# Gated delta: the output part of a head quad placed in the next quad's inverse, one square root per quad

## What was changed

The last five steps of a quad's output (scaling, transposing, copying out with the norm weight, projecting, adding to x) are done between the steps of the next quad's inverse; the last quad's stand behind the loop. VectorE multiplies `o` by the gate straight from the PSUM bank into a buffer of its own, ScalarE squares from the bank, and one square root and one reciprocal serve all four sequences. The query's norm factor is no longer multiplied in; it enters the epsilon under the root. `mix(3)` has a bank of its own. The next group's layer norm moves from quad 0 to quad 1. The new buffers lie where the weights of sublayer 12 were loaded, so those are now loaded after the weights of sublayer 11, at the start of the memory sublayer.

```diff
-    Z_BANK, O_BANK, T_BANK, G_BANK = (4, 5, 3, 4), (6, 7, 5, 7), (4, 6), (5, 6)
+    Z_BANK, O_BANK, X_BANK = (4, 3, 5, 4), (6, 7, 3, 5), (6, 7, 6, 3)
...
-            dve.tensor_scalar(rq[:, e, :, :], rsd[:, e, :, 0:H], float(P) ** -0.5, None, ALU.mult).then_inc(
-                s.factors_ready, 1)
+            dve.scalar_tensor_tensor(eq[:, e, :, :], sd[:, e, :, 0:H], LN_EPS * P, sd[:, e, :, 0:H], ALU.mult,
+                                     ALU.mult).then_inc(s.factors_ready, 1)
...
                     def decays():
                         if quad:
-                            pe.wait_ge(s.oT_ready, n4)
-                            pe.wait_ge(s.o_taken, n4)
+                            pe.wait_ge(s.z_copied, n4)
+                            pe.wait_ge(s.o_gated, n4)
...
                     def y_halves():
                         pe.wait_ge(s.up_ready, (quad + 1) * 3)
-                        pe.wait_ge(s.gate_done, n4 + GB)
+                        pe.wait_ge(s.m_ready, n4 + GB)
                         pe.wait_ge(s.v_ready, n4 + GB)
+                        if quad:
+                            pe.wait_ge(s.x_done, n4 - 1)
...
                     def mix(j):
                         pe.wait_ge(s.z_copied, n4 + j + 1)
-                        if j == 3:
-                            pe.wait_ge(s.o_taken, n4 + 2)
...
-                    y(2), gate(0, 1), x(2), gate(1, 0), gate(1, 1), turn_v()
-                    y(3), tile(3, 0), x(3), tile(3, 1), gate(2, 0)
-                    y(4), gate(2, 1), x(4), gate(3, 0), gate(3, 1)
-                    y_pairs(), tile(4, 0), x_pairs(), tile(4, 1), tile(5, 0)
-                    y_halves(), tile(5, 1), pe_squares(pe, quad, 0), x_halves(), pe_squares(pe, quad, 1)
+                    y(2), gate(0, 1), x(2), turn_v()
+                    if quad:
+                        turn_out(quad - 1, 0)
+                    gate(1, 0), gate(1, 1)
+                    y(3), tile(3, 0), x(3), tile(3, 1)
+                    if quad:
+                        project(quad - 1, 0), turn_out(quad - 1, 1)
+                    y(4), gate(2, 0), x(4), gate(2, 1)
+                    if quad:
+                        project(quad - 1, 1), turn_out(quad - 1, 2)
+                    y_pairs(), tile(4, 0), x_pairs(), tile(4, 1)
+                    if quad:
+                        project(quad - 1, 2), turn_out(quad - 1, 3)
+                    y_halves(), tile(5, 0)
+                    if quad:
+                        project(quad - 1, 3)
+                    x_halves(), tile(5, 1), gate(3, 0), gate(3, 1), pe_squares(pe, quad, 0), pe_squares(pe, quad, 1)
                     z(0), z(1), z(2), pe_squares(pe, quad, 2), z(3)
                     mix(0), mix(1), pe_squares(pe, quad, 3), mix(2), mix(3), pe_squares(pe, quad, 4)
-                    turn_out(0), turn_out(1), project(0), turn_out(2), project(1), turn_out(3), project(2), project(3)
+                turn_out(3, 0), turn_out(3, 1), project(3, 0), turn_out(3, 2), project(3, 1), turn_out(3, 3)
+                project(3, 2), project(3, 3)
...
+                    def gated(j):
+                        dve.wait_ge(s.o_squared, n4 + j + 1)
+                        dve.wait_ge(s.gate_done, n4 + j + 1)
+                        dve.tensor_tensor(O[:, j, :], bank[O_BANK[j]][:, :], sg[:, j, :], ALU.mult).then_inc(s.o_gated, 1)
...
                     update(4), invert(4), conv(2)
-                    cross(1), cross(0), conv(3)
-                    whole(0), whole(1), conv(4)
-                    take(0), conv(5), take(1), reduce(0), take(2), scale(0), reduce(1), take(3)
-                    scale(1), reduce(2), scale(2), reduce(3), scale(3)
-                    if quad == 0:
+                    if quad:
+                        scale(quad - 1, 3), add(quad - 1, 0)
+                    cross(1), cross(0)
+                    if quad:
+                        add(quad - 1, 1)
+                    conv(3)
+                    if quad:
+                        add(quad - 1, 2)
+                    whole(0), whole(1)
+                    if quad:
+                        add(quad - 1, 3)
+                    conv(4)
+                    gated(0), reduce(0), conv(5), gated(1), reduce(1), gated(2), reduce(2), gated(3), reduce(3)
+                    dve.wait_ge(s.o_sum, n4 + GB)
+                    dve.scalar_tensor_tensor(osum[:, :, :], osum[:, :, :], 1.0 / P, eq[:, e, :, :], ALU.mult,
+                                             ALU.add).then_inc(s.o_var, 1)
+                    if quad == 1:
                         norm.apply(dve, (g + 1) % GROUPS)
                     dve_factors(dve, quad)
...
-                    z(0), z(1), finish(4), z(2), z(3)
-                    square(0), finish(5), square(1), root(0), square(2), root(1), square(3), root(2)
-                    turned(0), root(3), turned(1)
-                    if quad == 0:
+                    z(0), z(1), z(2), z(3), finish(4)
+                    square(0), square(1), square(2), square(3), finish(5)
+                    act.wait_ge(s.o_var, quad + 1)
+                    act.activation(osd[:, :, :], osum[:, :, :], ACT.Sqrt).then_inc(s.o_sd, 1)
+                    if quad == 1:
                         norm.scalar_sd(act)
                     act_norm_sd(act, quad)
-                    turned(2), turned(3)
+                for j in range(GB):
+                    turned(3, j)
...
         for n in LAYERS_RUN:
-            core.load_weights(nc.sync, {9: 12, 10: 11, 11: -1}.get(n, n + 1))
+            for following in {9: (), 10: (11, 12), 11: ()}.get(n, (n + 1,)):
+                core.load_weights(nc.sync, following)
```

More of the change, by code:

```diff
@@ L1963, in gated_delta @@
             "y_copied", "x_ready", "up_ready", "wide_ready", "cross_ready", "y6_ready", "y6_copied", "x6_ready",
-            "whole_ready", "z_ready", "z_copied", "o_ready", "o_taken", "o_squared", "o_sum", "o_sd", "o_rsd",
-            "o_scaled", "o_gated", "oT_turned", "oT_ready", "out_ready", "x_done")
+            "whole_ready", "z_ready", "z_copied", "o_ready", "o_squared", "o_gated", "o_sum", "o_var", "o_sd",
+            "o_rsd", "o_scaled", "oT_turned", "oT_ready", "out_ready", "x_done")
         norm = Norm(core, stack, s, ahead=True)
@@ L1969, in sb @@
             return stack.enter_context(core.sbuf(name, shape, F32))
-        xnT, xnN = norm.xnT, sb("xnT_next", [P, KC, GT])
+        xnT = norm.xnT
         bg, az, cb = sb("b_gk", [P, GB, 32]), sb("b_gk_abs", [P, GB, 32]), sb("row_bias", [P, GB, 16])
@@ L1977, in gated_delta @@
         sd, rsd = sb("norm_sd", [P, 2, GB, 5]), sb("norm_rsd", [P, 2, GB, 5])
[L1978 to L1986, removed]
+        eq, rkk = sb("q_eps", [P, 2, GB, H]), sb("rkk", [P, 2, GB])
+        free = Views(core.region[0], [("sg", GB * BANK), ("o", GB * BANK), ("oT", 2 * BANK), ("vz", GB * P), ("next", KC * GT)])
+        sg, O, oT, vz = (free.split(n, c) for n, c in (("sg", GB), ("o", GB), ("oT", 2), ("vz", GB)))
+        xnN = free.split("next", KC)
+        M, A = sb("mix_weights", [P, GB, BANK]), sb("aT", [P, GB, BANK])
         Wt, Wc, ic = sb("invT", [P, GB, BANK]), sb("invT_blocks", [P, BANK]), sb("inv_blocks", [P, BANK])
@@ L2058, in pe_tile @@
                     pe.wait_ge(s.pad_ready, n - 1)
-                if c < 2 and p > 0:
-                    pe.wait_ge(s.x_done, GB * p)
                 if xT is xnN:
@@ L2074, in pe_squares @@
                     pe.wait_ge(s.cumT_ready, 1)
+                if p > 0:
+                    pe.wait_ge(s.oT_ready, GB * p)
             for j in range(GB):
@@ L2207, in _, with turn_out, project @@
             def _(pe):
+                def turn_out(quad, j):
+                    n = quad * GB + j
+                    pe.wait_ge(s.o_scaled, n + 1)
+                    if j:
+                        pe.wait_ge(s.oT_ready, n)
+                    elif quad == 2:
+                        pe.wait_ge(s.cumT_ready, 1)
+                    else:
+                        pe.wait_ge(s.ss_sd, quad + 1)
+                    for h in range(H):
+                        o = slice(h * P, (h + 1) * P)
+                        last = pe.transpose(bank[2][:, o], O[:, j, o], ident)
+                    last.then_inc(s.oT_turned, 1)
+                def project(quad, j):
+                    n = quad * GB + j
+                    pe.wait_ge(s.oT_ready, n + 1)
+                    if j == 0:
+                        pe.wait_ge(s.m_ready, quad * GB + GB + (3 if quad < 3 else 0))
+                    if j == 1:
+                        pe.wait_ge(s.v_ready, (min(quad + 1, 3) + 1) * GB)
+                    if j == 2:
+                        pe.wait_ge(s.x_done, n - 1)
+                    if j == 3:
+                        pe.wait_ge(s.y_copied, (min(quad + 1, 3) + 1) * (LM + 1))
+                    for h in range(H):
+                        last = pe.matmul(bank[X_BANK[j]][:, 0:D], oT[:, j % 2, h * P:(h + 1) * P], wo[:, 4 * quad + h, :],
```

(116 more changed lines are left out.)

## The program it belongs to

```python
x = x + _L3_attn_ref(_layernorm(x, axis=-1), ...)
x = x + _L3_xattn_ref(_layernorm(x, axis=-1), ctx_2048, mask_BxS2_bk0)

def _L3_attn_ref(hidden_states, qkv_w, g_w, b_w, gk_w, conv_w, out_norm_w, o_w):
    ...
    def step(Sstate, inp):
        q_t, k_t, v_t, a_t, b_t = inp
        Sstate = Sstate * a_t[..., None, None]
        v_pred = jnp.einsum('bhk,bhkv->bhv', k_t, Sstate)
        delta = (v_t - v_pred) * b_t[..., None]
        Sstate = Sstate + jnp.einsum('bhk,bhv->bhkv', k_t, delta)
        o_t = jnp.einsum('bhk,bhkv->bhv', q_t, Sstate)
        return (Sstate, o_t)
    ...
    g = (x @ g_w.T).reshape(B, S, H, DV)
    o = o * jax.lax.rsqrt(jnp.mean(o * o, axis=-1, keepdims=True) + EPS) * out_norm_w
    o = o * jax.nn.silu(g)
    return o.reshape(B, S, H * DV) @ o_w.T
```

## Where the time went without the edit

| | |
|---|---|
| median of three runs | 4698.97 us |
| the profiled execution's own time | 4682.29 us |
| its span | 4680.1 us |
| TensorE busy | 3747.2 us (80%) |
| VectorE busy | 2746.6 us (59%) |
| ScalarE busy | 1750.3 us (37%) |
| GpSimd busy | 853.1 us (18%) |
| granted TensorE clock, mean | 0.876 |

### Profiler output for the unedited kernel

One profiled execution on the slowest core, in us unless ns is written; L12 is line 12 of the kernel. 1 busy time (PEld: TensorE's weight loads), 2 busy tenths in 40 slices (PEclk: granted clock), 3 DMA queues, 4 the chain that ended last, 5 costly groups with the idle time before them and its releaser, 6 DMA issues. The chain is left out here.

```text
span 4680.1 us, 87071 instructions
## 1 busy us (share of the span) xinstructions
PE 3747.2 (80%) x35812; PEld 2426.2 (52%) x35812; DVE 2746.6 (59%) x5604; ACT 1750.3 (37%) x2978; POOL 853.1 (18%) x789
## 2 busy tenths in 40 slices
PE   7876887786988877579888788788888487978887
PEld 4543445454455444346656656556556354545555
DVE  6776755677244555531566566656556466766754
ACT  4433333343223333222343434334334244444432
POOL 2210000000024343200121111112112032322310
PEclk9986888897988886689899899899898699999988
DMA  1000000001010000100100000000000200000000
GB/s 56 0 31 11 0 12 0 28 4 45 0 55 0 0 27 0 63 0 0 42 2 3 2 3 2 2 3 2 2 3 2 102 1 0 0 0 0 0 0 18
DMA packets 15528, 61.33 MB, mean 13 GB/s; under 512 B 544, under 2 KB 11296, under 8 KB 13600
## 3 DMA queue, kind: packets, MB, share of 16 engines
q1 hardware_dynamic: 15264, 57.37, 3.2%
HBM read 55.27 MB, written 2.10 MB: 12 GB/s over the span
## 5 line engine op out<-in xcount | busy, mean ns | idle before, releaser
L2766 PE MATMUL bank<-l_xnT,weights_odd 128*128 128x512 f32 x512 | 247.9, 632 | 15.8 <-ACT l_qk_heads L2890 8.4
L1531 POOL TENSOR_TENSOR l_q_rotated<-l_q_rotated,l_q_rotation_part 128x512 f32<-128x512 f32 x32 | 40.0, 1272 | 1159.3 <-DVE l_q_rotation_part L1494 1158.7
L2851 POOL TENSOR_TENSOR l_halves_swapped<-l_halves_swapped,constants 128x512 f32<-128x512 f32 x128 | 147.7, 1154 | 388.8 <-ACT l_halves_swapped L2883 388.8
L354 POOL TENSOR_TENSOR l_att_probs<-l_att_probs,l_att_max 128x512 f32<-128x512 f32 x128 | 133.2, 1041 | 399.7 <-DVE l_att_max L326 399.7
L281 PEld LDWEIGHTS bank<-constants,l_att_probs 128*128 128x128 f32 x832 | 96.4, 144 | 180.3 <-ACT l_att_probs L380 85.2
L281 PE MATMUL bank<-constants,l_att_probs 128*128 128x128 f32 x832 | 136.4, 288 | 61.6 <-DVE l_att_probs L312 38.9
L380 ACT ACTIVATE l_att_probs<-l_att_probs 128x512 f32<-128x512 f32 x208 | 131.4, 632 | 145.1 <-POOL l_att_probs L354 108.4
L2538 ACT COPY l_off_diag_y_then_z<-bank 128x512 f32<-128x512 f32 x80 | 46.9, 586 | 365.9 <-PE bank L2271 300.4
L370 ACT COPY l_att_probsT<-bank 128x512 f32<-128x512 f32 x208 | 120.8, 581 | 150.5 <-PE bank L281 149.9
L2766 PEld LDWEIGHTS bank<-l_xnT,weights_odd 128*128 128x128 f32 x512 | 100.1, 203 | 137.5 <-issue 105.3
L2439 DVE TENSOR_TENSOR l_invT_blocks<-l_invT_blocks,bank 128x512 f32<-128x512 f32 x64 | 44.0, 688 | 215.8 <-PE bank L2282 215.8
(11 more groups left out here) (474 smaller groups left out, 9497.9 us busy)
## 6 DMA issues: line engine op xcount, KB each, us to landing
weights_odd<-in_weights_dram SPq DMA_DIRECT2D x1, 7314.0 KB, 20.4
weights_odd<-in_weights_dram SPq DMA_DIRECT2D x1, 7248.5 KB, 19.8
weights_even<-in_weights_dram SPq DMA_DIRECT2D x1, 4618.0 KB, 13.8
weights_even<-in_weights_dram SPq DMA_DIRECT2D x1, 4608.0 KB, 13.6
weights_odd<-in_ctx_dram SPq DMA_DIRECT2D x2, 2048.0 KB, 11.9
weights_even<-in_weights_dram SPq DMA_DIRECT2D x1, 3468.0 KB, 10.8
weights_even<-in_weights_dram SPq DMA_DIRECT2D x1, 3072.0 KB, 10.3
weights_odd<-in_weights_dram SPq DMA_DIRECT2D x1, 2132.0 KB, 8.6
```

Of the source, the lines that this page charges most:

```text
L354: pool.tensor_tensor(v, v, self.mx[:, u % R, :].unsqueeze(2).broadcast_to([P, 4, P]), ALU.subtract).then_inc(s.shifted, 1)
L2766: last = pe.matmul(out, a, b, start=(k == 0), stop=(k == KC - 1))
L2851: pool.tensor_tensor(by_seq(sw[:, n % 2, :]), by_seq(sw[:, n % 2, :]), table("rope128_sin"), ALU.mult).then_inc(s.rot_sin, 1)
```

## Measured

Run time stayed within half a per cent, up by 0.41%.

The changed kernel takes 4717.05 us (median of 19 runs, 4694.15 to 4736.73) against 4699.77 us before (median of 19 runs, 4686.66 to 4709.65). The ratio is 1.0041, 95% interval 1.0028 to 1.0054: 0.41% slower, some 19 us. The profiled execution took 4711.59 us.

What follows compares the result with a forecast made beforehand. The prediction took one chain at each quad's end, mix through projections to the next decays, to set the time there, and TensorE to nearly fill the inverse. Terms: -15 + 10 + 10 + 14 = +19 us, or 4718 us, range 4680 to 4750.

Steps and rivals of the forecast that it cites:

- The saving at the quad's end: Between quads, first mix to next decays: 11 us instead of 23.3 us, so about 11 us saved at each of 12 passages.
- The moved 10 us: Transposes and projections moved into the next quad's inverse: 10 us, 1 to 2 us absorbed; net gain 1.2 us a passage.
- The step that took TensorE's work for the limit: In the inverse: TensorE already fills it nearly without gaps, so only 1 to 2 us of stalls may absorb moved work.
- The other way: Inverse stalls swallow most of the moved 10 us: passages give 5 us each, about 4673 us; faster by over 0.2%: 0.27.
- The fourth quad and the norm: Fourth quad's output starts later, and next group's norm delays exponents: each some 2.5 us a pass, 10 us in all.
- The weight load: Memory sublayer's first pass: 4618 KB more stand ahead of the context it waits for, costing 13.8 us.

## Looking back

### Why the prediction was right, and for which reasons

The forecast was 4718 us and a loss of 19 us; measured were 4717.05 us and a ratio of 1.0041. That the terms would nearly cancel, with a small loss left, was forecast rightly. That the total came within 1 us is luck: some terms were too large, others were missing, and the timelines' own sum, 4.4 us a pass and 10.6 us for the load, is 28 us in one pair of executions, against 17 us by the medians.

**The main cause of the outcome.** What the change saves at a quad's end is spent again in the next quad's inverse, and there one order of two instructions on VectorE costs more than the whole loss. A late step of the inverse on TensorE, `y_halves`, waits for the third addition to x, which VectorE reaches only behind a convolution: 1.77 us at each of the 12 passages from one quad to the next, 21.3 us in all. Behind the wait, in five of the 12 passages, TensorE needs 17.3 to 19.0 us to the first mix, at a granted clock of 0.82 to 0.90, and not 15.70 us at 1.00: 11.5 us more. With that addition ahead of the convolution and nothing else changed all 12 take 15.70 us, and the kernel took 4667.85 us against 4682.95 us, 0.9971 of the time before and by the two ratios some 33 us less than the changed kernel: the loss turns into a gain. That the wait alone brings the clock down is not shown: in three passages of the kernel before, which has no such wait, it fell in the same place too (12.94 us at 0.87 and not 11.32 us).

**The saving at the quad's end: right in size, with one reason wrong.** The forecast was that the decays start 11 us after the first mix and not 23.3 us, with VectorE's sums, root and factors holding up the exponents for some 1 to 2 us. Measured were 9.66 us, and 0.97 us more from the decays to the first inverse step in quad 1. For the 9.66 us the reasons given, the squares behind an activation and the convolution between the gated products, are the ones that the timeline shows. The 0.97 us have another cause than the one forecast: VectorE has its sums and factors done and waits 0.41 us for the decays. They stand behind a wait of 4.24 us and take 2.09 us at a granted clock of 0.50, in all 12 passages; before they took 1.17 us at 1.00. That this term came out near its size is luck.

```profile
2354.43 2.09 PE L2262 MATMUL bank<-l_cum_rows,constants 32*128 32x128 f32 x32 [4.24 <-DVE weights_even L2492]
...
2356.51 4.23 DVE L2444 SCALAR_TENSOR_TENSOR l_mix_weights<-bank,l_row_bias,constants 128x128 f32<-128x128 f32 x16 [0.41 <-PE bank L2262]
```

**The moved 10 us: the net was right, its parts were not.** The forecast was that 10 us of transposes and projections come back in an inverse that TensorE fills, less 1 to 2 us of stalls, with an unpriced new wait at `y_halves`, net a gain of 1.2 us a passage. The stretch from the first inverse step to the first mix grew by 11.8 us (47.3 to 59.1 in quads 1 to 3); with the saving at the end, 14.1 us a passage on the mean, and the 1.0 us of slower start the net is a gain of 1.3 us. That this meets the 1.2 us is luck: the forecast had 11 us saved and 9.8 us spent, measured were 13.1 and 11.8 us, and a second execution with the kernel before's instructions had 48.5 us for the stretch and not 47.3. The step that took TensorE's work for the limit was wrong as it stood: with three quarters of that work left out the stretch was 58.8 us, 0.3 us shorter, because the wait for the addition grew to 3.4 to 3.8 us a passage and the matmuls behind it ran in part at the lower clock. Only with the addition ahead of the convolution does the work count: the stretch is then 55.8 us, and 50.8 us with the three quarters left out. So the term should have read: some 8.5 us for the moved work and the moved gates together (47.3 to 55.8) and 3.3 us for the wait and the clock behind it. The wait was named and given no price; it is the largest single term that could have been avoided.

**The other way, a gain of 5 us a passage.** It was to come if the stalls within the inverse swallowed the moved work. With the wait removed 8.5 us are seen and not 10, so they swallow at least 1.5 us; how much more is open, as the 8.5 us hold what the moved gates cost too. The gain came from another side: a wait that the change had put in.

**The gates: missed.** In quad 0, which has no output part to take in, the stretch grew too. In the second pass, with the granted clock at 1.00 in both kernels, it grew by 2.6 us at nearly the same busy time of TensorE. Before, and after the change (start and end, length, busy times of PE, PEld, DVE, ACT and POOL, granted clock, DMA share, GB/s):

```profile
2626.38:2672.75 46.37, 41.11 (x1341) 29.36 (x1341) 25.74 (x40) 17.76 (x30) 7.21 (x9) 1.00 0.02 4
```

```profile
2635.43:2684.41 48.98, 41.43 (x1341) 29.10 (x1341) 25.74 (x40) 16.55 (x28) 7.21 (x9) 1.00 0.02 4
```

The gate's matmuls stood in gaps of the inverse, and some were moved behind `y_halves`. Up to that step this pass takes as long as before (34.98 against 35.06 us), though TensorE is busy 2.4 us less there and now waits for VectorE's inverse steps (0.48 us twice) where a gate had stood; from there to the first mix it takes 14.00 us and not 11.31. The forecast had no term for this.

**The fourth quad and the norm.** The last quad's output was to start later by some 2.5 us a pass. From first mix to last addition it takes 25.07 us and not 24.33, 0.7 us more: four scalings in a row come early enough. The next group's norm was priced at 2.5 us a pass; quad 2, which now takes it, needs 2.6 us more from decays to inverse than quad 1 (16.01 against 13.38). Quad 3's start is 2.5 us slower too, of which 1.0 us is common to the passages and 1.5 us were not foreseen: TensorE comes to the quad from a wait of 4.24 us, and at the lower clock not only the decays take longer (2.09 us and not 1.17), but also the key products behind them (2.08 and not 1.16) and the transposes of the normed x (up to 1.91 and not 1.04), which the exponents wait for there. By the timelines a pass then gains 3 x 1.3 us and loses 3.4 (quad 0), 2.6 (norm), 1.5 (quad 3's start) and 0.7 us (its output), 4.3 us in all.

**The weight load.** It was priced at 13.8 us, the time that the load takes by itself. The first context wait grew from 22.01 to 32.59 us, by 10.6 us: the term was some 3 us too large; queued behind another load it delayed what follows by less than the 13.8 us that it took by itself. The kernel before with this load order alone was 1.0014 (1.0002 to 1.0025) of its time, some 7 us. Moving the load one sublayer later took the wait back to 21.35 us, but made sublayer 11's first instruction wait 15.49 us and not 5.50, and the whole was 1.0031 (1.0016 to 1.0046) of the time before, not clearly better than the change.

**What stays open.** How much of the 33 us is the clock and how much the wait is known from one pair of executions only (15.8 us of TensorE's busy time, 18.8 us of waiting, of 48.3 us; 5.5 us of that busy time belong to one pass of quad 0, which has no such wait). The changed kernel and the one with the addition ahead were not run side by side: each was set against the kernel before in its own series (4699.77 and 4682.95 us), so the 33 us come from two ratios. The kernels that leave out part of the work were run once each.

### What to carry to other kernels

When work is moved into another stage, look first at what that stage's engines wait for in program order: a short instruction behind a long independent one on the same engine turned a gain of 0.3% into a loss of 0.4%. A stage in which two engines are nearly even does not answer to a cut in either one's work; take the work away and see whether the wait grows in its place. A buffer given to a stage can push a load into a place where something waits, and its price is read there.

### What the runs showed of the hardware

TensorE's granted clock was at the lower level (0.50) behind a wait of 3.80 us, and the 32 matmuls of 64x64 then took 3.64 us and not 2.04 us; the loss outlasted the wait by some 14 us. The Trainium skill, "TensorE: Matmul & The Clock Gate", Part 1, says that the clock has two levels, 1.2 and 2.4 GHz, and that activity releases the throttle; the two durations here, 1.8 apart, agree with the two levels. The clock also falls without one long wait: quad 0's inverse took 49.0 us in three passes of the changed kernel and 55.49 us in the first, with the same instructions, and TensorE's longest wait between its first inverse step and the fall was 1.29 us:

```profile
2289.28:2344.77 55.49, 48.97 (x1340) 33.62 (x1341) 25.74 (x40) 16.55 (x28) 7.20 (x9) 0.85 0.01 3
```

Its granted clock is 0.85 against 1.00 in the second pass, and TensorE's busy time is 48.97 us against 41.43 us. The runs of the changed kernel lie up to 43 us apart, and the slower ones show the lower clock: the six above 4727 us have means of 0.869 to 0.872, the seven below 4713.6 us 0.874 to 0.876. That passes like this one make the difference fits, but is not shown.
